# Softmax sums as extra columns of the value matmul, block transposes on VectorE, and a changed order in steps two and three of a Swin block

### What is the reference?

```python
h = layernorm(x, norm1_g, norm1_b)
h = roll(h, (-3, -3), axis=(1, 2))
hw = windows(h)                                   # (B * 64, 49, 128)
q, k, v = split_heads(hw @ qkv_w + qkv_b)         # 16 heads of 8
attn = softmax(q * SCALE @ k.T + bias[None] + MASK)
ow = merge_heads(attn @ v) @ proj_w + proj_b
x = x + roll(unwindow(ow), (3, 3), axis=(1, 2))
m = gelu(layernorm(x, norm2_g, norm2_b) @ fc1_w + fc1_b)
x = x + m @ fc2_w + fc2_b
```

### What was edited?

The matmuls with ones are gone. The V tiles hold, beside the 16 channels of a pair of heads, two columns of ones (one for each head), so that the values matmul of 32 columns for each pair gives the heads and their sums together; the two pairs of a column group go to the two halves of PV. VectorE transposes PV in blocks of 32 by 32 (128 x 448) to a tile that has queries on partitions, takes the reciprocal of 28 columns, multiplies two times 112 columns, and transposes back (128 x 448) to oT. PV is free (`pv_read`) after the first transpose. In step one the division of the group stands behind the residual and the maxima. The roll by 3 columns moves from oT to the loads, the stores and the permutation, and the edge copies go. In step two TensorE does the first half of fc2 ahead of the score pass and the V projection behind it; before, it was the other way round. `mneg` has two columns of ones.

```diff
-OTW = TOK + 4
+BLOCK = 32
+BLOCKS = 7
...
-                perm[img * IMG + (WS * ww + j + SHIFT) % IMG, (ww * 2 + img) * WS + j] = 1
+                perm[img * IMG + WS * ww + j, (ww * 2 + img) * WS + j] = 1
...
-    unit = [*hidden, "Pa", "Pb", "Qa", "Qb", "Ka", "Kb", "Va", "Vb", "Fa", "T1a", "T1b", "Ta", "Tb", "Fb"]
+    unit = [*hidden, "Pa", "Pb", "Qa", "Qb", "Ka", "Kb", "Fa", "Va", "Vb", "T1a", "T1b", "Ta", "Tb", "Fb"]
...
-        inv = sb("inv", [128, SLOT // 2])
-        oT = [sb(f"oT{i}", [128, WS, OTW]) for i in range(2)]
+        by_query = sb("by_query", [128, 2, BLOCKS, BLOCK])
+        inv = sb("inv", [128, 2, BLOCKS, 2])
+        divided = sb("divided", [128, BLOCKS, 2, PHD])
+        oT = [sb(f"oT{i}", [128, WS + 1, TOK]) for i in range(2)]
...
+        edges = ((0, SHIFT, IMG - SHIFT), (IMG - SHIFT, 0, SHIFT))
         def load(sp, rows, j):
             j %= BUFS
             for row, t, n in rows:
                 for img in range(2):
-                    sp.dma_start(X[j][IMG * img:IMG * img + IMG, t:t + n, :],
-                                 xr[:, bass.ds(in_range(row + IMG * img, n), n), :]).then_inc(x_in[j], 16)
+                    for at, col, width in edges:
+                        sp.dma_start(X[j][IMG * img + at:IMG * img + at + width, t:t + n, :],
+                                     xr[col:col + width, bass.ds(in_range(row + IMG * img, n), n), :]
+                                     ).then_inc(x_in[j], 16)
         def store(sp, rows, j):
             j %= BUFS
             for row, t, n in rows:
                 for img in range(2):
-                    sp.dma_start(outr[:, bass.ds(in_range(row + IMG * img, n), n), :],
-                                 X2[j][IMG * img:IMG * img + IMG, t:t + n, :]).then_inc(y_out[j], 16)
+                    for at, col, width in edges:
+                        sp.dma_start(outr[col:col + width, bass.ds(in_range(row + IMG * img, n), n), :],
+                                     X2[j][IMG * img + at:IMG * img + at + width, t:t + n, :]
+                                     ).then_inc(y_out[j], 16)
         def hot(order, part):
...
+            dve.wait_ge(zeroed, 1)
+            for i in range(2):
+                last = dve.memset(mneg[i][:, :, PHD:PHD + 2], 1.0)
+            last.then_inc(mneg_set, 1)
...
-            for e in range(2):
-                for odd_pair in range(2):
-                    left = PHD * odd_pair + HD * e
-                    last = dve.memset(ones[HALF * e:HALF * e + N, odd_pair, left:left + HD], 1.0)
             dve.wait_ge(scratch_out, 32)
             for i in range(2):
-                dve.memset(vb[i][:], 0.0).then_inc(blocks_set, 1)
+                dve.memset(vb[i][:], 0.0).then_inc(blocks_zeroed, 1)
+            dve.wait_ge(blocks_zeroed, 2)
+            for i in range(2):
+                for e in range(2):
+                    blocks = vb[i][HALF * e:HALF * e + N].rearrange("p w (h c) -> p (w h) c", c=BLOCK)
+                    dve.memset(blocks[:, :, PHD + e:PHD + e + 1], 1.0).then_inc(blocks_set, 1)
...
-            def invert_sums(group):
-                dve.reciprocal(inv[:], PV[:, SLOT // 2:SLOT]).then_inc(den_inverted, 1)
-            def heads_out(g, unit, group, o):
-                dve.wait_ge(den_inverted, group + 1)
-                shape = "p (w m i j) -> p m w i j"
-                pv = PV[:, 0:SLOT // 2].rearrange(shape, w=2, m=2, i=WS)
-                per = inv[:].rearrange(shape, w=2, m=2, i=WS)
-                for img in range(2):
-                    left = IMG * img + SHIFT + 2 * WS * g
-                    dst = o[:, :, left:left + 2 * WS].rearrange("p i (w j) -> p w i j", w=2)
-                    last = dve.tensor_tensor(dst, pv[:, img], per[:, img], ALU.mult)
-                if g < GROUPS - 1:
-                    last.then_inc(heads_done, 1)
-                    return
-                last.then_inc(heads_written, 1)
-                dve.wait_ge(heads_written, unit + 1)
-                dve.tensor_copy(o[:, :, 0:SHIFT], o[:, :, IMG:IMG + SHIFT]).then_inc(edge_moved, 1)
-                dve.wait_ge(edge_moved, unit + 1)
-                dve.tensor_copy(o[:, :, IMG:IMG + SHIFT], o[:, :, TOK:TOK + SHIFT]).then_inc(heads_done, 1)
+            def turn_heads(group):
+                pv = bass.AP(PV, 0, [[512, 128], [SLOT // 2, 2], [1, BLOCKS * BLOCK]])
+                dve.transpose(by_query[:].rearrange("p b n c -> p b (n c)"), pv).then_inc(pv_read, 1)
+            def divide_heads(g, group, o):
+                dve.wait_ge(pv_read, group + 2)
+                dve.reciprocal(inv[:], by_query[:, :, :, PHD:PHD + 2]).then_inc(sums_inverted, 1)
+                dve.wait_ge(sums_inverted, group + 1)
+                for b in range(2):
+                    dve.tensor_tensor(divided[:, :, b].rearrange("p n (e d) -> p n e d", e=2),
+                                      by_query[:, b, :, 0:PHD].rearrange("p n (e d) -> p n e d", e=2),
+                                      inv[:, b].unsqueeze(3).to_broadcast([128, BLOCKS, 2, HD]),
+                                      ALU.mult).then_inc(heads_divided, 1)
+                dve.wait_ge(heads_divided, 2 * group + 2)
+                left = 2 * WS * g
+                tokens = o[:].rearrange("p i (m x) -> p i m x", m=2)[:, :, :, left:left + 2 * WS]
+                dve.transpose(tokens.rearrange("p i m (w j) -> p i w m j", j=WS),
+                              divided[:].rearrange("p n b c -> p (n b c)")).then_inc(heads_written, 1)
...
                         biased_scores(g, kinds, group)
                         dve.wait_ge(pv_full, group + 1)
                         shift_rows((g + 1) % GROUPS, group + 1)
-                        invert_sums(group)
-                        heads_out((g - 1) % GROUPS, u4 + (j + 1 if g else j), group, oT[(j if g else j - 1) % 2])
+                        turn_heads(group)
+                        if g != 1:
+                            divide_heads((g - 1) % GROUPS, group, oT[(j if g else j - 1) % 2])
                         if g == 1:
-                            residual(s, (j,), past, u4 + (j - 1), s * 128 + (STORED + 64 * ((j - 1) // BUFS)))
+                            residual(s, (j,), past, u4 + (j - 1), s * 256 + (STORED + 128 * ((j - 1) // BUFS)))
                         maxima((g + 2) % GROUPS, group + 2)
                         if g == 0:
-                            dve.wait_ge(x_in[nxt], s * 128 + 64 * (1 + (j + 2) // BUFS))
+                            dve.wait_ge(x_in[nxt], s * 256 + 128 * (1 + (j + 2) // BUFS))
                             layernorm_stats(0, X[nxt], u4 + (j + 3))
                         if g == 1:
+                            divide_heads(0, group, oT[j % 2])
                             layernorm_stats(1, X2[past], u4 + (j + 1))
...
                 tiles = probs[g % 2][0:ROWS_USED].rearrange("k i (w p q) -> k i w p q", w=GW, p=2)
-                for p in range(2):
-                    for cg in range(4):
-                        mm(PV[32 * cg:32 * cg + 32, SLOT // 2:SLOT].rearrange("p (w q) -> p w q", w=GW),
-                           ones[0:ROWS_USED, p, :], tiles[:, cg, :, p, :], start=(p == 0), stop=(p == 1))
                 for w in range(GW):
                     for p in range(2):
+                        cols = PV[:, SLOT // 2 * p:SLOT // 2 * (p + 1)].rearrange("m (i w j) -> m w i j", i=WS, j=WS)
                         for cg in range(4):
-                            left = 2 * PHD * (2 * cg + p) - PHD * p
-                            last = mm(PV[32 * cg:32 * cg + 32, N * w:N * w + N],
-                                      vb[j % 2][0:ROWS_USED, GW * g + w, left:left + 2 * PHD],
-                                      tiles[:, cg, w, p, :], start=(p == 0), stop=(p == 1))
+                            last = mm(cols[32 * cg:32 * cg + 32, w],
+                                      vb[j % 2][0:ROWS_USED, GW * g + w, BLOCK * (2 * cg + p):BLOCK * (2 * cg + p + 1)],
+                                      tiles[:, cg, w, p, :], start=True, stop=True)
...
-                        wait_apart(pe, heads_done, group + 1)
+                        wait_apart(pe, pv_read, group + 1)
                         turn_maxima((g + 1) % GROUPS)
                         weigh_values(j if g else j - 1, (g - 1) % GROUPS, group)
                         if g == 0:
                             fc1(s, (j,), (0, 1))
                         if g == 1:
-                            pe.wait_ge(heads_done, s * UG + (4 * j + 2))
+                            pe.wait_ge(heads_written, s * UG + (4 * j + 1))
                             project_heads(s, (j,), (j - 1) % 2)
                         if g == 2:
-                            values(s, j)
+                            fc2(s, (j,), 0)
                             wait_all_read(pe, s, [(j, x) for x in ("Qa", "Qb", "Ka", "Kb")])
                         if g == 3:
                             pe.wait_ge(normed[0], s * UNITS + (j + 3))
...
```

(39 more changed lines are left out.)

### Where does the old version spend its time?

One profiled execution on the slowest core, in us unless ns is written; L12 is line 12 of the kernel. 1 busy time (PEld: TensorE's weight loads), 2 busy tenths in 40 slices (PEclk: granted clock), 3 DMA queues, 4 the chain that ended last, 5 costly groups with the idle time before them and its releaser, 6 DMA issues.

```text
span 4808.7 us, 226465 instructions
## 1 busy us (share of the span) xinstructions
PE 4563.7 (95%) x97193; PEld 3397.7 (71%) x97193; DVE 3913.3 (81%) x8804; ACT 2993.6 (62%) x4390; POOL 2344.7 (49%) x2336
## 2 busy tenths in 40 slices
PE   3999999999999999999999999999999999999999
PEld 0777777767777777777777777777777777677777
DVE  2888888888788788888878888888887888888886
ACT  0666666666666666666666666666666666666665
POOL 1455445545545544544544554554554454454454
PEclk9999999999999999999999999999999999999999
DMA  1000000000000000000000000000000000000000
GB/s 52 16 23 27 23 27 26 23 27 27 24 26 27 23 26 24 27 27 23 26 23 26 25 25 26 25 25 27 25 25 27 23 27 23 27 27 23 27 27 26
DMA packets 224767, 124.16 MB, mean 26 GB/s; under 512 B 19066, under 2 KB 223242, under 8 KB 223370
## 3 DMA queue, kind: packets, MB, share of 16 engines
q1 hardware_dynamic: 219634, 107.88, 7.9%
q10 hardware_dynamic: 4106, 1.17, 0.1%
HBM read 57.31 MB, written 51.69 MB: 23 GB/s over the span
## 4 chain that ended last, share of the span: by engine, by line
PE 76%; DVE 16%; issue 6%; ACTq 1%; DVEq 0%; POOL 0%; DMA 0%; ACT 0%; POOLq 0%
PE GB L853 18%; PE GB L845 16%; PE AT L809 9%; PE PV L827 6%; PE PV L821 6%; PE GB L764 5%; DVE mneg L619 5%; PE GB L747 5%; PE AT L786 4%; DVE inv L634 3%; PE AT L805 3%; DVE probs L610 3%; DVE X L664 3%; PE AT L797 3%; PE PV L771 1%
## 5 line engine op out<-in xcount | busy, mean ns | idle before, releaser
L492 ACT ACTIVATE probs<-probs 113x784 f32<-113x784 f32 x1024 | 878.7, 858 | 1311.8 <-DVE probs L610 1301.2
L404 POOL TENSOR_TENSOR rstd<-vareps,minus_half 112x7 f32<-112x7 f32 x259 | 389.0, 1502 | 2369.1 <-DVE vareps L603 2369.1
L407 POOL TENSOR_SCALAR xn<-X,moments,rstd 112x128 f32<-112x128 f32 x1813 | 1412.6, 797 | 54.8 <-POOL rstd L404 54.8
L610 DVE TENSOR_TENSOR probs<-AT,bias 113x784 f32<-113x784 f32 x1024 | 949.0, 969 | 241.9 <-PE AT L809 241.9
L619 DVE TENSOR_REDUCE mneg<-AT 113x16 bf16<-113x784 f32 x1028 | 951.7, 967 | 59.3 <-DVE X L664 28.6
L853 PE MATMUL GB<-w,gT 128*112 128x128 f32 x7280 | 862.4, 276 | 3.4
L853 PEld LDWEIGHTS GB<-w,gT 128*112 128x112 f32 x7280 | 809.5, 177 | 39.3 <-ACT hT L457 30.5
L845 PE MATMUL GB<-h2T,w 128*128 128x448 f32 (+1 forms) x2080 | 773.0, 515 | 1.1 <-ACT h2T L462 1.1
L634 DVE RECIPROCAL inv<-PV 128x196 f32<-128x196 f32 x513 | 704.0, 1372 | 1.0 <-PE PV L827 1.0
L499 ACT ACTIVATE gT<-GB,bias 128x448 f32<-128x448 f32 (+1 forms) x1040 | 579.7, 587 | 76.4 <-PE GB L845 54.7
L845 PEld LDWEIGHTS GB<-h2T,w 128*128 128x128 f32 x2080 | 369.5, 191 | 257.3 <-ACT gT L499 78.8
(11 more groups left out here) (63 smaller groups left out, 5074.2 us busy)
## 6 DMA issues: line engine op xcount, KB each, us to landing
X<-in_x SPq DMA_DIRECT2D x262, 112.0 KB
out_dram<-X SPq DMA_DIRECT2D x256, 112.0 KB
X<-in_x SPq DMA_DIRECT2D x262, 84.0 KB
out_dram<-X SPq DMA_DIRECT2D x256, 84.0 KB
first_hot<-k_hot SPq DMA_DIRECT2D x2, 1200.5 KB
vb<-k_hot SPq DMA_DIRECT2D x2, 384.5 KB
w<-in_L_conv_fc_w ACTq DMA_DIRECT2D x2, 256.0 KB
bias_scratch<-vb SPq DMA_DIRECT2D x2, 150.1 KB, 2.8
```

Of the source, the lines that this page charges most:

```text
L407: last = pool.tensor_scalar(dst[:, t, :], src[:, t, :], moments[i][:, t, 0:1], rstd[i][:, t:t + 1], ALU.subtract, ALU.mult)
L492: nc.scalar.activation(tile, tile, ACT.Exp).then_inc(probs_ready, 1)
L610: dve.tensor_tensor(probs[g % 2][0:ROWS_USED, strips, cols].rearrange("p r (w c) -> p r w c", c=PAIR), AT[0:ROWS_USED, strips, cols].rearr ...
```

### How fast was the old version?

| what | value |
| --- | --- |
| median of 3 runs | 4818.78 us |
| the profiled execution's own time | 4810.5 us |
| its span | 4808.7 us |
| granted TensorE clock, mean | 0.989 |
| TensorE matmul busy | 4563.7 us (95%) |
| TensorE weight load busy | 3397.7 us (71%) |
| VectorE busy | 3913.3 us (81%) |
| ScalarE busy | 2993.6 us (62%) |
| GpSimd busy | 2344.7 us (49%) |
| chain that ended last | TensorE 76%, VectorE 16%, issue 6% |

### What happened to the run time?

Slower: a run takes 5.8% more time than it did.

| | before | after |
| --- | --- | --- |
| median of 4 runs | 4819.6 us | 5099.32 us (5098.79 to 5101.42) |
| ratio | | 1.058, 95% interval 1.0565 to 1.0597 |
| span of the profiled execution | 4808.7 us | 5097.3 us |
| TensorE matmul busy | 4563.7 us (95%) | 4382.6 us (86%) |
| VectorE busy | 3913.3 us (81%) | 3908.0 us (77%) |

A forecast was written before the change was run, and what follows sets the result against it. The prediction took TensorE to bound most steps, with only step one ending on VectorE. Gains of 0.67, 0.5 and 0.95 less 0.3 gave 1.8 us a unit, 230 us over 128 units: 4600 us, range 4500 to 4730.

The forecast's parts named there:

- the 16 ones matmuls of a step go: TensorE, every step: removing the 16 ones matmuls takes 0.67 us off the chain, 2.7 us in a unit.
- Step zero was forecast to gain 0.67 us: Step zero of a unit: the full 0.67 us of removed ones matmuls is gained, as VectorE has room.
- three to gain 0.5: Step three: 0.5 us gained, as VectorE's scores, shift, turn, division and maxima last about as long as TensorE's work.
- VectorE's total hardly moves: VectorE, per step: transposes, small reciprocal and products add 1.9 us, about what the old reciprocal and PSUM products free.
- The forecast's other side: VectorE: transposes of 1.2 us each add 5 us a unit, making it the bound; about 4870 us. Slower: chance 0.09.
- step one gains 0.95 us: Step one: reciprocal and products, 1.9 us, leave the chain ahead of the residual, 0.6 comes in; TensorE's work limits the gain.
- step two loses 0.3 us: Step two: VectorE arrives later, its division now behind step one's maxima; TensorE has only the values projection as cover.
- The sum, 1.8 us a unit: All four steps together: 1.8 us gained a unit, 230 us over 128 units, less a little for waits.

### Why was the prediction wrong?

The main cause of the slower time is the loads and stores, which the prediction did not price at all. The change moves the roll by 3 columns into them and so cuts each transfer of 56 columns into one of 53 and one of 3. A transfer of 53 columns (by 3 or 4 rows) holds the sync queue 3.1 to 5.2 us, where one of 56 held it about half a microsecond (1.9 us for four); the 16 issues of a unit fill 37.5 us, more than a unit of the kernel before lasts (36.3 us), and the queue became the bound: 88% of the chain that ended last, and VectorE's layernorm statistics waited 414.8 us for X. The kernel before with nothing but its transfers cut in the same way took 5099.18 us, the changed kernel 5099.32 us. With the 53 columns moved as 48 and 5, so with more transfers, the changed kernel took 4872.69 us; with pieces of 52 and 4 it took 4858.85. It is the width, not the count. The title above leaves this move of the roll out; and the diff changes TensorE's order in step two alone, not in step three.

By the Trainium skill, "DMA: Bandwidth & Descriptors", section "Why a DMA increments its semaphore by 16 and not by 1", a transfer issued from the sync queue runs on the largest number of engines, up to 16, that divides the slowest dimension of both sides: 14 for 56 columns, 1 for 53 (a prime), 13 for 52, 16 for 48. The runs agree: with 53 columns one packet was under way for 81% of the time, at 21 GB/s, and with 56 up to 16 at once, in bursts of about 200 GB/s. But 53 is the only wide piece that ran whose width has no divisor from 2 to 16, so that it is the divisor, and not something else about 53, rests on the page; and the profiles do not say which engine carried a packet.

The granted clock fell too, 0.989 to 0.954, but it is not what the time hangs on: the kernel before with cut transfers ran at 0.976 and took just as long.

There is a second cause, hidden below the first. With loads and stores of 56 columns in one piece the changed kernel still took 4870.8 us, 1% over the kernel before. The new products of the division have both inputs in SBUF (before, one was in PSUM), and in seven units of eight the second product of step one began inside GpSimd's addition of the projection's bias: 112 products took 2.19 us in place of 0.27, and 112 x 1.91 = 214 us. (Behind the stalls of the queue, with pieces of 53 and 3 columns, only 20 did.) Holding GpSimd back until the product is done took the time, with pieces of 48, 5 and 3, from 4872.69 to 4641.89 us. In the kernel before no product lay beside this addition, so the old products show nothing of it; but VectorE's bias add, which has one input in PSUM and one in SBUF, began 129 times inside GpSimd's other addition of 112 x 896 and took 0.96 to 0.98 us, as it did elsewhere. The Trainium skill, "SBUF — State Buffer", section "Who interferes with whom", says that a VectorE instruction with two SBUF inputs contends with a GpSimd instruction that reads SBUF, and that the one which comes second waits in full; for this pair of instructions the trace agrees (2.39 us for two products beside 2.12 us of GpSimd). It does not for another: products beside GpSimd's normalisations, 0.8 us each, which read X in SBUF too, took 0.28 us at most in the kernel with 56 columns in one piece, and in the changed kernel ten of them took 0.32 to 0.48. There the measurement decides: not every GpSimd instruction that reads SBUF holds a product up for its whole length.

The steps of the prediction, one by one:

- That the 16 ones matmuls of a step go, 0.67 us of TensorE's chain: right in TensorE's busy time, wrong in the time for two steps of four. Step zero was forecast to gain 0.67 us and three to gain 0.5; both kept their lengths (9.16 and 8.12 to 8.14 us at the median of 128 units, in every kernel that ran). For step zero the prediction took TensorE's busy time for the bound, and the window of the kernel before has it busy for 9.16 of 9.16 us:

```profile
2413.40:2422.56 9.16, 9.16 (x165) 5.45 (x168) 8.33 (x22) 6.86 (x10) 0.00 (x0) 1.00 0.18 47
```

  It was full, and a second chain of equal length ran beside it: scores, bias add, exponentials, ScalarE's load of the gelu's table, gelu, fc1. The 0.67 us turned into a wait for ScalarE. Before, TensorE's weight load waited 0.55 us for the gelu:

```profile
2419.28 0.30 PEld L845 LDWEIGHTS GB<-h2T,w 128*128 128x128 f32 x2 [0.55 <-ACT gT L499]
```

  and after, 1.23 us, at the same distance from the step's start (5.95 us):

```profile
2511.26 0.30 PEld L853 LDWEIGHTS GB<-h2T,w 128*128 128x128 f32 x2 [1.23 <-ACT gT L508]
```

  In the kernel that is free of both causes the chain that ended last runs through ScalarE in step zero (start us, us, what):

```profile
2504.97 0.97 DVE probs L625
2505.97 0.04 ACT probs L503
...
2506.84 1.28 ACT L510
2508.14 0.64 ACT gT L510
...
2508.82 3.28 PE GB L855 x10
2512.10 0.28 PE AT L819 x4
```

  In step three it is the chain of scores, bias add, exponentials and ScalarE's copy of the turned rows (hT), on which the last matmuls of the step wait: hT began 3.97 us after the step's start before the change and 3.96 after it (medians).

- That VectorE's total hardly moves, with a transpose at 0.6 us: right. The transposes took 0.64 and 0.41 us (the second has 224 columns, not the 448 of the prediction and of the description of the change), the reciprocal 0.33, the products 0.27 each. The forecast's other side, slower because transposes are slow, did not happen; the slower time came by two other ways.
- That step one gains 0.95 us: right in mechanism and too small. It gained 1.2 us (8.79 to 7.57).
- That step two loses 0.3 us: with the collision taken away it lost nothing (9.33 to 9.26 us at the median); with it, 1.9 us. TensorE's new order in this step is worth 29 us: with the V projection put back ahead of the score pass, and both causes taken away, the kernel took 4670.45 us in place of 4641.89.
- The sum, 1.8 us a unit and 4600 us: with both causes taken away the units averaged 34.91 us against 36.29, 1.38 us less, and the kernel took 4641.89 us. That this lies near the forecast is in part luck: steps zero and three gained nothing of their 1.17 us, step one gained more than its share and step two did not lose. The step that failed, and that turned the sign, is the list of what the change adds: it had TensorE and VectorE, and put at nothing both the transfers (some 270 us in the kernel before when cut alike) and what a VectorE instruction with two SBUF inputs meets on GpSimd (some 220 to 230 us once the queue is free).

### What carries over to other kernels?

When a diff changes the shape of a transfer, price the issue of it: a queue that was idle (here 4.5 us busy in a unit of 36) can become the bound through the width of a piece (53 columns, where 56, 52 and 48 were cheap), and one column less, or one piece more, gives it back. When an operand of VectorE moves from PSUM to SBUF, look for what GpSimd does in the same stretch; a wait that orders the two can be worth far more than it costs (here 65 us of GpSimd's waiting for some 220 to 230 us). And an engine that is busy 100% of a step is the bound only if no other chain of the same length ends there: before counting on removed work, follow the next chain to its end.

### What did the runs show of the hardware?

- A load or store of 53 columns by 4 rows of 512 bytes held the sync queue up to 5.2 us and moved 21 GB/s, with one packet under way at a time for 81% of the time; cut to 48, 5 and 3 columns, twelve issues together took 5.5 to 5.9 us.
- The floor set by the queue is sharp: two kernels with different computations and the same transfers ended at 5099.32 and 5099.18 us.
- A VectorE product of two SBUF tiles that started 24 ns or more after a GpSimd addition of SBUF tiles took 2.2 us in place of 0.27; where the two started within 15 ns of each other, the product took 0.27 and GpSimd 2.22 to 2.27 us against 2.07 to 2.16. A VectorE addition with one input in PSUM was not held up by such an addition in any of 129 cases.
- VectorE transposed 448 columns in 32 by 32 blocks from PSUM in 0.64 us and 224 columns from SBUF in 0.41, and its reciprocal took 1.37 us for 196 columns and 0.33 for 28.
